# A decoder layer on one core: gate logits of the last four tiles from raw rows, and the masked second product in quarter order 0, 2, 1, 3

**Profiler page.** One profiled execution on the slowest core, in us unless ns is written; L12 is line 12 of the kernel. 1 busy time (PEld: TensorE's weight loads), 2 busy tenths in 40 slices (PEclk: granted clock), 3 DMA queues, 4 the chain that ended last, 5 costly groups with the idle time before them and its releaser, 6 DMA issues.

```text
span 594.9 us, 15144 instructions
## 1 busy us (share of the span) xinstructions
PE 562.0 (94%) x5584; PEld 331.1 (56%) x5584; DVE 455.0 (76%) x838; ACT 356.0 (60%) x454; POOL 266.3 (45%) x194
## 2 busy tenths in 40 slices
PE   8899998899999999999999999999999999978798
PEld 7784355444444444444444458457756778532486
DVE  3646623899999999999999977897897765678752
ACT  2543665999999999999999982233133332232000
POOL 3064662666666666666666646235145321000100
PEclk9799999999999999999999999999999999899999
DMA  9702555444444444444434201100000000000012
GB/s 239 237 11 85 184 171 174 133 150 145 147 143 146 147 146 145 147 145 146 142 129 137 86 2 43 35 1 0 0 2 2 0 1 1 2 0 1 10 62 72
DMA packets 30095, 53.06 MB, mean 89 GB/s; under 512 B 5900, under 2 KB 19004, under 8 KB 30060
## 3 DMA queue, kind: packets, MB, share of 16 engines
q1 hardware_dynamic: 28752, 52.36, 27.8%
q10 hardware_dynamic: 1308, 0.25, 0.4%
HBM read 43.88 MB, written 8.72 MB: 88 GB/s over the span
## 4 chain that ended last, share of the span: by engine, by line
PE 38%; SPq 27%; issue 15%; DVE 10%; DMA 6%; ACT 2%; POOL 2%; POOLq 1%; DVEq 0%; ACTq 0%
SPq L443 23%; PE ps L1110 6%; PE ps L1122 6%; PE ps L949 5%; PE ps L1164 5%; PE ps L974 4%; PE ps L992 3%; DMA side<-d_bound 3%; DMA big<-in_L_xattn_w_v_dram 2%; PE ps L1039 2%; DVE ring L1313 2%; SPq L453 2%; PE ps L835 1%; SPq L448 1%; PE ps L931 1%
## 5 line engine op out<-in xcount | busy, mean ns | idle before, releaser
L1313 DVE TENSOR_TENSOR ring<-ps,side 128x1024 f32<-128x1024 f32 x192 | 226.4, 1216 | 29.6 <-PE ps L974 27.4
L770 ACT ACTIVATE ring<-ring 128x1024 f32<-128x1024 f32 x192 | 192.5, 1056 | 4.5 <-DVE ring L1313 3.6
L580 POOL TENSOR_TENSOR ring<-ring,xn_f 128x1024 f32<-128x1024 f32 x64 | 153.5, 2399 | 89.4 <-ACT ring L765 89.4
L974 PE MATMUL ps<-side 97*32 97x512 bf16 x2048 | 139.7, 381 | 9.8 <-DMA side<-d_bound 5.0
L992 PE MATMUL ps<-ring,v_st 128*32 128x256 f32 x2048 | 133.3, 379 | 0.4 <-ACT ring L770 0.3
L992 PEld LDWEIGHTS ps<-ring,v_st 128*32 128x32 f32 x2048 | 61.5, 109 | 51.7 <-ACT ring L770 1.6
L974 PEld LDWEIGHTS ps<-side 97*32 97x32 bf16 x2048 | 47.2, 95 | 75.3 <-DVE ring L1313 15.7
L765 ACT ACTIVATE ring<-ps 128x1024 f32<-128x1024 f32 x64 | 64.8, 1013 | 2.8 <-PE ps L974 2.8
L637 POOL TENSOR_TENSOR ring<-ring,x_s 128x1024 f32<-128x1024 f32 x16 | 30.4, 1902 | 78.1 <-DVE x_s L1381 78.1
L804 ACT ACTIVATE ring<-ring 128x1024 f32<-128x1024 f32 x16 | 16.9, 1057 | 76.9 <-DVE ring L1409 76.9
L1122 PE MATMUL ps<-xvw,ring 128*128 128x256 f32 x256 | 57.9, 380 | 0.6 <-ACT ring L677 0.6
(11 more groups left out here) (205 smaller groups left out, 655.7 us busy)
## 6 DMA issues: line engine op xcount, KB each, us to landing
side<-d_line SPq DMA_DIRECT2D x16, 832.0 KB, 11.4
xn_f<-d_eline SPq DMA_DIRECT2D x16, 576.0 KB, 12.1
d_k<-side SPq DMA_DIRECT2D x8, 384.0 KB, 2.5
d_q<-ring SPq DMA_DIRECT2D x8, 384.0 KB, 2.6
side<-d_q SPq DMA_DIRECT2D x32, 96.0 KB
side<-d_k SPq DMA_DIRECT2D x32, 96.0 KB
xt<-in_x_dram SPq DMA_DIRECT2D x4, 512.0 KB, 12.7
side<-d_q SPq DMA_DIRECT2D x32, 64.0 KB
```

Of the source, the lines that this page charges most:

```text
L580: pool.tensor_tensor(r_, r_, eslab[:, u // 2, jt * P:jt * P + S], ALU.mult).then_inc(factor_done, 1)
L770: act.activation(r_, r_, ACT.Exp).then_inc(exp_done, 1)
L974: last = pe.matmul(ps[32 * c:32 * c + 32, 2 * slot_of[gi] + q, :], st_k[0:STACK, u, jt * P + 32 * c:jt * P + 32 * c + 32], st_q[0:STACK, u ...
L1313: dve.tensor_tensor(ring[:, g % TPB, :], ps[:, 2 * slot_of[g]:2 * slot_of[g] + 2, :].rearrange("p a b -> p (a b)"), slab[:, u // 2, at:at ...
```

**Starting point.**

| what | us |
|---|---|
| median of 3 runs | 595.68 (595.55 to 598.56) |
| the profiled execution's own time | 596.63 |
| its span | 594.9 |
| last addition of the second attention block, VectorE, begins | 506.63 |
| ten digit constants, VectorE, from 514.75 | 1.84 |
| route chain begins | 516.75 |
| routes known, first copy of them | 523.72 |
| first digit step begins | 526.28 |
| pass after the last digit begins | 550.28 |
| first matmul of the second product begins | 560.75 |
| last matmul of the second product ends | 592.14 |

**Task.**

```python
x = x + attn(layernorm(x)); x = x + xattn(layernorm(x), ctx_768)      # x: (2, 1024, 256)
h = layernorm(x)
gate_scores = softmax(h @ w_gate_w + w_gate_b)                        # 8 experts
_, top_idx = top_k(gate_scores, 2)
masked = gate_scores * one_hot(top_idx, 8).sum(-2)
route = masked / (masked.sum(axis=0, keepdims=True) + 1e-6) * 2       # sum over the batches
_, seq_ids = top_k(transpose(route, (2, 0, 1)), 512)                  # per expert and batch
hg = gelu(h[seq_ids] @ W1[e] + b1[e])                                 # 64 units per expert
out[seq_ids] += hg @ W2[e] + b2[e]
x = x + out
```

**Patch.** The gate logits of tiles 12 to 15 are computed from the rows before normalisation: a transpose of `xt`, a product with gate weights from which the column mean is taken off (`centre`), and a multiplication by the reciprocal deviation on VectorE. Three of the raw transposes stand between or right after the last products of the second attention block. The normalisation of group 3 itself moves to GpSimd, and its transposes stand behind the first three pieces (before: four) of the first product. The digit constants are set earlier. The equality test and the tie pass are cut into halves of 512 tokens. Only quarter 0 gets its flags by matmul; those of quarters 2, 1 and 3 go to DRAM and come back spread over the unit rows, one half of the partitions by SyncE's queue, the other by ScalarE's. The second product takes four tiles at a time in three quarters, with the unit rows outermost, and the last quarter tile by tile.

```diff
                 plan.append(("out", t - OUT_LAG))
+            if t - OUT_LAG in (13, 14):
+                plan.append(("raw", t - OUT_LAG - 1))
             plan += extras.get(t, [])
-        plan += [("norm3", 3), ("gates", 0), ("norm3T", 3), ("gl", 3)]
+        plan += [("raw", 14), ("gl", 12), ("gl", 13), ("norm3", 3), ("raw", 15), ("gates", 0), ("gl", 14), ("gl", 15), ("gateT", 0)]
...
             elif kind in ("oT", "norm2T", "norm3T"):
-                jobs += [(kind, (k, c), "dve" if (kind, k, c) == ("norm3T", 3, 1) else "act") for c in range(CC)]
+                jobs += [(kind, (k, c), "act") for c in range(CC)]
+            elif kind == "centre":
+                jobs += [("centre", 0, "dve")]
+            elif kind == "raw":
+                jobs += [("raw", k, "act")]
             elif kind == "gates":
-                jobs += [("gates", 0, "act"), ("gateT", 0, "dve")]
-            elif kind == "gl":
-                jobs += [("gl", k, "dve")]
+                jobs += [("gates", 0, "act")]
+            elif kind == "gateT":
+                jobs += [("gl", 0, "dve"), ("gateT", 0, "dve")]
...
         w1_order = [(m, n) for n in range(4) for m in range(NM)]
-        W1_EARLY, W1_NEXT = 4, 1
-        jobs += [("w1", k, "act") for k in w1_order[:W1_EARLY]]
+        W1_EARLY, W1_NEXT = 3, 1
+        jobs += [("w1", k, "act") for k in w1_order[:W1_EARLY]] + turns("norm3T", 3)
...
         jobs += [("w1", k, "act") for k in w1_order[W1_EARLY + W1_NEXT + 10:]]
-        for n in range(4):
-            jobs += [("mask", (m, n), "dve") for m in range(NM)]
-            if n:
-                jobs += [("w2", t, "dve") for t in range(4 * n - 4, 4 * n)]
-        jobs += [("w2", t, "dve") for t in range(12, NT)]
+        quarters = (0, 2, 1, 3)
+        out_order = [4 * n + i for n in quarters for i in range(4)]
+        jobs += [("mask", m, "dve") for m in range(NM)] + [("w2", t, "dve") for t in out_order]
...
+
+        def spread_flags(eng, n, a):
+
+            rows = d_sel.rearrange("(b m a) t -> a b m t", b=B, a=2)[a, n // 2, :, (n % 2) * 512:(n % 2 + 1) * 512]
+            eng.dma_start(mask_sb[a * SUB:(a + 1) * SUB, n - 1, :, :],
+                          rows.unsqueeze(0).broadcast_to([SUB, NM, 512])).then_inc(mask_in[n - 1], 16)
...
                     sp.dma_start(copy[b * 64 + c:b * 64 + c + 57:8, b, :], ffn_b2).then_inc(ffn_in, 16)
-            for t in range(NT):
-                sp.wait_ge(out_done, t + 1)
-                sp.dma_start(out.rearrange("b (t p) c -> (b t) p c", p=P)[t], o_out[:, t % 4, 0:D]).then_inc(stored[t % 4], 16)
+            for hf in range(2):
+                cols = slice(hf * 512, (hf + 1) * 512)
+                sp.wait_ge(chosen, hf + 1)
+                sp.dma_start(d_sel[:, cols], sel_b[0:P:8, cols]).then_inc(sel_out, 16)
+                sp.wait_ge(sel_out, 16 * (hf + 1))
+                for n in range(2 - hf, 4, 2):
+                    spread_flags(sp, n, 0)
+            for i, t in enumerate(out_order):
+                sp.wait_ge(out_done, i + 1)
+                sp.dma_start(out.rearrange("b (t p) c -> (b t) p c", p=P)[t], o_out[:, i % 4, 0:D]).then_inc(stored[i % 4], 16)
...
                         pool.tensor_copy(b2p[:, :, :], b2x1).then_inc(b2_ready, 1)
+            pool.wait_ge(last_stats, 1)
+            i_ = ln_order.index(("norm3", 3))
+            after(pool, "norm3T", (1, 1))
+            for i in range(4):
+                pool.tensor_scalar(xn[:, i_ % 2, i, :], xt[:, 12 + i, :], mv[:, i, 0:1], ln_s[:, 2, i:i + 1],
+                                   ALU.subtract, ALU.mult).then_inc(ln_done if i == 3 else ln_tile, 1)
             pool.wait_ge(thr_known, 1)
-            pool.tensor_scalar(equal, rr, r_s[:, 1:2], None, ALU.is_equal).then_inc(equal_done, 1)
+            for hf in range(2):
+                cols = slice(hf * 512, (hf + 1) * 512)
+                pool.tensor_scalar(equal[:, cols], rr[:, cols], r_s[:, 1:2], None, ALU.is_equal).then_inc(equal_done, 1)
...
                     turned_group(kind, k)
+                elif kind == "raw":
+                    act.activation(raw_T[:, k - 12, :, :].rearrange("p c q -> p (c q)"), result(act, "raw", k)[:, 0:2 * P],
+                                   ACT.Copy).then_inc(act_took, 1)
...
                 if i == W1_EARLY:
+                    turned_group("norm3T", 3)
...
                                bias=b1_sb[:, m:m + 1]).then_inc(act_took, 1)
+            for hf in range(2):
+                act.wait_ge(sel_out, 16 * (hf + 1))
+                for n in range(2 - hf, 4, 2):
+                    spread_flags(act, n, 1)
...
                     end(last)
+                elif kind == "centre":
+                    pe.wait_ge(gate_in, 16)
+                    b_ = job(pe, "centre", 0)
+                    for c in range(CC):
+                        last = pe.matmul(b_[:, 0:E], ones[:, :], gw_sb[:, c, 0:E], start=(c == 0), stop=(c == CC - 1))
+                    end(last)
+                elif kind == "raw":
+                    b_ = job(pe, "raw", k)
+                    taken(pe, index["xo", k])
+                    for c in range(CC):
+                        last = pe.transpose(b_[:, c * P:(c + 1) * P], xt[:, k, c * P:(c + 1) * P], ident[:, :])
+                    end(last)
+                elif kind == "gl":
+                    taken(pe, index["raw", k])
+                    if k == 12:
+                        taken(pe, index["centre", 0])
+                        b_gl = job(pe, "gl", 0)
+                    for c in range(CC):
+                        last = pe.matmul(b_gl[:, (k - 12) * E:(k - 11) * E], raw_T[:, k - 12, c, :], gw_c[:, c, :],
+                                         start=(c == 0), stop=(c == CC - 1), skip_group_check=True)
+                    if k == 15:
+                        end(last)
+                elif kind == "gateT":
...
                         last = pe.transpose(b_[:, i * P:i * P + 96], gT[:, i * P:(i + 1) * P], ident[0:96, 0:96])
-                    end(last)
-                    keep_warm(job(pe, "norm3T", (3, 0)), WARM_GATE)
-                elif kind == "gl":
-                    b_ = job(pe, "gl", k)
-                    keep_warm(b_, WARM_GATE)
-                    for c in range(CC):
-                        taken(pe, index["norm3T", (k, c)])
-                    for t in range(4):
-                        for c in range(CC):
-                            last = pe.matmul(b_[:, t * E:(t + 1) * E], lnT[:, c, (4 * k + t) * P:(4 * k + t + 1) * P],
-                                             gw_sb[:, c, 0:E], start=(c == 0), stop=(c == CC - 1), skip_group_check=True)
...
-            def second(t):
-
-                b_ = job(pe, "w2", t)
+            def second(tiles, ready):
+
+                banks = [job(pe, "w2", t) for t in tiles]
                 for m in range(NM):
-                    pe.matmul(b_[:, 0:D], hid[:, m, t * P:(t + 1) * P], w2[:, m, :], start=(m == 0), stop=False)
-                end(pe.matmul(b_[:, 0:D], sel_b[:, (t % TPB) * P:(t % TPB + 1) * P], b2p[:, t // TPB, :],
-                              start=False, stop=True))
+                    ready(m)
+                    for t, b_ in zip(tiles, banks):
+                        pe.matmul(b_[:, 0:D], hid[:, m, t * P:(t + 1) * P], w2[:, m, :], start=(m == 0), stop=False)
+                for t, b_ in zip(tiles, banks):
+                    end(pe.matmul(b_[:, 0:D], sel_b[:, (t % TPB) * P:(t % TPB + 1) * P], b2p[:, t // TPB, :],
+                                  start=False, stop=True))
...
                 hidden(k)
+            turn_by_tile("norm3T", "norm3", 3)
...
                 hidden(k)
-            b_ = job(pe, "mask", (0, 0))
-            keep_warm(b_, WARM_MASK)
+            pe.wait_ge(b2_ready, 1)
             pe.wait_ge(chosen, 1)
-            pe.wait_ge(b2_ready, 1)
-            for n in range(4):
-                for m in range(NM):
-                    end(pe.matmul(job(pe, "mask", (m, n)), pick[:, (n // 2) * NM + m, :],
-                                  sel_b[:, (n % 2) * 512:(n % 2 + 1) * 512], start=True, stop=True))
-                if n:
-                    taken(pe, index["mask", (NM - 1, n - 1)])
-                    for t in range(4 * n - 4, 4 * n):
-                        second(t)
-            taken(pe, index["mask", (NM - 1, 3)])
-            for t in range(12, NT):
-                second(t)
+            for m in range(NM):
+                end(pe.matmul(job(pe, "mask", m), pick[:, m, :], sel_b[:, 0:512], start=True, stop=True))
+            second(out_order[0:4], lambda m: taken(pe, index["mask", m]))
+            second(out_order[4:8], lambda m: pe.wait_ge(masked, m + 1))
+            pe.wait_ge(chosen, 2)
+            second(out_order[8:12], lambda m: pe.wait_ge(masked, NM + m + 1))
+            for t in out_order[12:16]:
+                second([t], lambda m: pe.wait_ge(masked, 2 * NM + m + 1))
...
```

(96 more changed lines are left out.)

**Estimate beforehand.** It took a nearly serial chain over the last 88 us to bound the kernel; gains of 4.0, 4.7 and 2.1 us, together 10.8, less 1.0 lost: 595.7 - 10.8 + 1.0 = 586.0 us, range 583.0 to 590.0.

**Effect.** Change in run time: -1.6%.

The changed kernel takes 587.62 us (median of 4 runs, 586.13 to 588.31) against 596.95 us (4 runs, 595.55 to 598.56): ratio 0.9839, 95% interval 0.9801 to 0.9878, faster by 9.3 us. The profiled execution has a span of 584.4 us instead of 594.9.

The account below looks back on a forecast made before the run.

Parts of the forecast that it names:

- The route chain was to begin 4.0 us earlier: Between attention block and digit steps: raw rows and earlier constants start the route chain near 512.8 instead of 516.75 us.
- 0.8 us had been allowed for that: Ahead of the last addition of the attention block: the added transposes cost TensorE about 0.8 us.
- The second product was to begin 4.7 us earlier: Behind the digit steps: halves and release by the first masked piece start the second product near 556.05, not 560.75 us.
- the piece of the first product that had moved behind the digits: Behind the digit steps: one more piece, 1.7 us, holds TensorE until about 554.9 on the old clock of events.
- Two flag groups of 1.03 us were to leave the stream: In the second product: two inserted groups of flag matmuls of 1.03 us each leave TensorE's stream, 2.1 us saved.
- The flags were to arrive in time: In the second product: flags through DRAM come without a stall, as quarter 2 has some 7 us of products ahead.
- The danger named in the forecast: Flag transfers of about 11.4 us each queue up, TensorE stalls until about 591 us, time near 600 us.
- 1 us was to be lost: Early pieces at half clock hold back the replication of the routes by up to 2.3 us; 1 us taken.

**Why the prediction was right, and where its steps missed.**

The main cause: the time ahead of the second product is one serial chain, and it became about 7.9 us shorter; the second product itself, which TensorE runs without gaps, lost 1.8 us of flag matmuls. Counted from the last cross attention logits, the kernel is 9.65 us shorter in the profiled executions. The new front alone (logits from raw rows, early constants) gives 3.49 us, the new tail alone (halved tie pass, flags through DRAM, new order) 6.10 us, and 3.49 + 6.10 = 9.59: two independent gains in series. The forecast was 586.0 us in 583 to 590; measured 587.62, against 596.95 before. Term by term the runs show 4.33 + 4.38 + 1.77 - 0.83 = 9.65 us where the forecast had 4.0 + 4.7 + 2.1 - 1.0 = 9.8 (its terms add to 585.9 us rather than 586.0). Three terms were right in kind and off by about 0.3 us each, with signs that partly cancel, and the loss came from another place than forecast; so the closeness of the total is in part luck.

**The route chain was to begin 4.0 us earlier.** It began 4.33 us earlier: 4.78 us less after the last addition of the attention block, and 0.45 us given back ahead of it, where two raw transposes and a small product with ones now stand; 0.8 us had been allowed for that. It was not one cause: with the digit constants put back into their old place and form the chain began 2.06 us later. The other 2.27 us are left to the raw rows and to the normalisation that moved from VectorE to GpSimd.

**The second product was to begin 4.7 us earlier for the halved tie pass and the early release.** It was 4.38 us. In the kernel before (first lines) the flags are chosen 7.37 us after the pass behind the digits begins, in the changed kernel (second lines) the first half of them after 4.63: 2.74 us for the halves. From there to the first product it is 3.10 us before and 1.46 after, as the first masked piece releases TensorE and not the fourth: 1.64 us.

```profile
550.28 1.28 DVE L1504 TENSOR_SCALAR_CACHE_REDUCE ring<-ring,r_s 128x1024 bf16<-128x1024 f32 x1
...
556.96 0.69 DVE L1509 TENSOR_TENSOR side<-ring 128x1024 bf16<-128x1024 bf16 x1
...
558.21 4.87 DVE L1515 TENSOR_TENSOR big<-ps,big 128x512 f32<-128x512 f32 x8 [0.55 <-PE ps L1190]
```

```profile
545.93 1.28 DVE L1566 TENSOR_SCALAR_CACHE_REDUCE ring<-ring,r_s 128x1024 bf16<-128x1024 f32 x1
...
550.14 0.42 DVE L1576 TENSOR_TENSOR side<-ring 128x512 bf16<-128x512 bf16 x1
...
551.18 2.48 DVE L1589 TENSOR_TENSOR big<-ps,big 128x512 f32<-128x512 f32 x4 [0.55 <-PE ps L1206]
```

With the tie pass whole again, and everything else kept, the start moved back by 2.83 us. The forecast let the piece of the first product that had moved behind the digits hold TensorE, and that piece ended as foreseen, at 550.58 us, 4.65 us after the pass began; the first flags were chosen at 550.56, so neither held up the other. What the forecast had too short is the way from there to the first product: 1.44 us, not 1.15. The running count of half the tokens took 1.63 us while GpSimd tested the second half for equality, and 1.21 us for the second half without GpSimd beside it; a shorter first count would not have moved the start much, as TensorE was held until 550.58 anyway.

**Two flag groups of 1.03 us were to leave the stream.** The stream fell by 1.77 us, from 31.39 to 29.62. With all flags by matmul again it took 31.36 us, with both groups back in it. The term was right in kind and too large: 1.03 us runs to the end of a group's last matmul, but in the kernel before the next product begins 0.87 us after the group that starts at 568.20, and twice 0.87 is 1.74:

```profile
569.07 1.89 PE L1164 MATMUL ps<-side,big 128*128 128x256 f32 x8
```

**The flags were to arrive in time.** They did, by about 0.9 us for quarter 2: the first piece was ready at about 558.5 us and TensorE came to it at 559.43. The danger named in the forecast, a transfer so slow that the kernel ends near 600 us, did not come: each half of a quarter's flags landed 4.5 us (one queue) or 5.6 us (the other) after its issue, as medians, not the 11.4 us of the larger load that it was reckoned from. That nothing was lost to the transfer hangs on the order. With the quarters in the order 0, 1, 2, 3 TensorE waited 4.83 us for the flags, ran the next quarter at a granted clock of 0.51 (9.75 us instead of 7.07), and the kernel took 594.23 us.

**This step failed: 1 us was to be lost because the early pieces of the first product run at half clock and hold back the copies of the routes.** The granted clock was 1.00 from 510 to 520 us, where it had been 0.83, the three pieces took 5.34 us, and ScalarE had made the copies of the last group (by 518.3 us) before the routes were known (first copy 519.0). The loss was nothing there. Why the clock stayed up is open; in all six profiled kernels with the new front it did at this place, and in the other kernel with the old front, the one with the new tail alone, it fell as in the kernel before (0.72 from 515 to 520 us). A loss of about the same size came from elsewhere: the route chain took 7.48 us instead of 7.00, with GpSimd's normalisation running beside it, and the ten digit steps 24.36 instead of 24.00. That the total came out near the forecast owes something to this. Most of the chain's 0.48 us can be seen in the lines (changed kernel, timeline of GpSimd and of four steps of the chain):

```profile
509.50 4.98 POOL L682 TENSOR_SCALAR xn_f<-xt,mv,ln_s 128x256 f32<-128x256 f32 x4 [12.08 <-DVEq L1276]
...
511.89 0.30 DVE L1518 TENSOR_TENSOR side<-side,m 128x128 f32<-128x128 f32 x1
...
512.22 0.53 DVE L1520 TENSOR_TENSOR side<-side,m 128x128 f32<-128x128 f32 x1
...
512.79 0.29 DVE L1521 TENSOR_TENSOR side<-side 128x128 f32<-128x128 f32 x1
...
513.44 0.52 DVE L1523 TENSOR_TENSOR side<-m,side 128x128 f32<-128x128 f32 x1
```

Two of the steps take 0.52 and 0.53 us where their likes take 0.29, both inside GpSimd's 4.98 us. In the run with the constants put back, whose chain began 0.7 us before GpSimd ended, all took 0.29 and the chain 7.01 us. No run takes only GpSimd's normalisation away, so that it is the cause rests on this timing. The Trainium skill, SBUF — State Buffer, section "SBUF: two separate sides", says that a VectorE operation with two SBUF inputs and a GpSimd operation that reads SBUF exclude each other on a shared pair of ports, the later one blocking for the whole of the other. The trace agrees that operations with two inputs are the ones that grow; it does not show blocking for a whole GpSimd operation (4.98 us for four, 1.25 each): the step from 512.22 to 512.75 us ends inside a GpSimd operation that runs from 511.93 to 513.28 (the profile's times for GpSimd are rough). The growth is 0.24 us, and 0.42 for the running count, and other steps with two inputs keep 0.29 us.

The 0.36 us in the digit steps is one single step of 2.77 us among steps of 2.40 (two starts 535.97 and 538.74). It is there in all six profiled kernels with the new front and in neither with the old one. Within it one operation on a single column begins 0.51 us after the one before it, instead of 0.15; what it waits for stays open.

```profile
538.54 0.16 DVE L1562 TENSOR_TENSOR r_s<-r_s 128x1 uint32<-128x1 uint32 x1 [0.51 <-DVE r_s L1559]
```

**What to carry to other kernels.**

Look first for what stands on a serial chain without need: constants that nothing on the chain feeds (2.06 us here, for an earlier place and for no longer waiting for one another), and a normalisation that a linear product can have applied to its result (2.27 us here, with the normalisation itself moved to another engine). Where a stage works through halves, let the first half release the next engine, and put the work that depends on a slow path, like a round trip through DRAM, behind work that doesn't: the same flags cost TensorE no wait in one order and 4.83 us of waiting in another. And read off what a matmul group takes out of a stream from its start to the next start (0.87 us here), not from its start to its own end (1.03). Count an idle stretch of TensorE at possibly more than its length, as the products behind it may run at the lower clock.

**What the runs showed of the hardware that was not expected.**

The price of an idle TensorE can go beyond the wait. With the quarters in the order 0, 1, 2, 3 it idled 4.83 us and the products of the next quarter took 9.75 us instead of 7.07; with the whole tie pass, and without the matmuls that kept it busy before, it idled 2.82 us and the first quarter took 8.17 instead of 7.15; with the digit constants put back it idled 4.02 us and eight transposes took 1.94 us instead of 1.06. The granted clock in the stretches of 5 us around them was 0.51, 0.66 and 0.72. But the wait alone does not decide it. An idle stretch of 2.43 us ahead of the route transposes left the clock at 1.00 in the changed kernel and lowered it in the one with the whole tie pass, one of 2.76 us left it at 1.00 in the kernel before, and there the clock fell to 0.68 between 515 and 520 us behind 10 us (505 to 515) in which TensorE was busy for 9.75. The Trainium skill, TensorE: Matmul & The Clock Gate, section "HAM oscillation — how this bites in real kernels", tells of a kernel whose TensorE is put back to the lower clock by its waits and runs the next work cold. The runs agree for the three waits above; the other three cases show that a wait can pass without it, and that the clock can fall without one.

Normalising four tiles of 128x256 took GpSimd 4.98 us where VectorE had taken 1.38 for the same rows. Nothing waited for it, as the transposes that need it came only at 516.26 us, 1.8 us after it ended; but the route chain beside it grew by 0.48 us.
